# Packing q and k two heads to a strip, and adding the prefix sums before the attended values are turned

## The edit

Of the 128 dims of heads 0 to 7, each head takes 16 rows, two heads to a strip of 32. The four remaining heads stand in a second block, each of them twice. The keys are copied with a row mask, so that the other head of the strip meets zeros; for this the first key block is copied in two versions. q and k are thus made in two rounds, and the scores still multiply 32 rows. The weights of v and of the output are put in the new order of the heads.

The prefix sums are turned by three small products to one value for each row and tile; VectorE adds them to the attended values while it copies them, which ScalarE copied before. Twelve transposes then turn the attended values, after v and not after the second round, and VectorE divides all of a batch at once. The transposes of the normalised rows of batch b + 1 are issued ahead of the last values of batch b. The sums stand in VectorE's order between the two layernorms, ahead of the convolution and behind it; in the last batch they stand behind the placing of the first twelve token tiles.

```diff
+HEAD_OF = [0, 2, 4, 6, 1, 3, 5, 7, 8, 10, 9, 11]
+TWICE = [8, 9, 10, 11, 9, 8, 11, 10]
+Q_OF, K_OF = (0, 0, 1), (2, 4, 3)
+KEY_BLOCKS = 3
...
-        by_token = att_all[:, 0:2, 0:2 * HG * HC4].rearrange("p a (h d) -> p a h d", d=HR)
-        attended = probs[:, 0:NT * D].rearrange("p (a h d) -> p a h d", a=2, d=HD)
+        by_token = att_all.rearrange("p g (t q d) -> p g t q d", t=NT, q=4)
+        attended = probs[:, 0:NT * D].rearrange("p (t g q d) -> p g t q d", g=HG, q=4, d=HD)
...
+                act.wait_ge(pt_done, b + 1)
+                if b > 0:
+                    act.wait_ge(ot_copied, HG * b)
+                nc.scalar.activation(prefT[:].rearrange("p g t -> p (g t)"), misc[:, 480:480 + HG * NT], ACT.Copy
+                                     ).then_inc(pt_copied, 1)
...
-                    if n > PER_GROUP and n % PER_GROUP == 3:
-                        sums(b, n // PER_GROUP - 1)
-                sums(b, HG - 1)
-
-            def sums(b, g):
-
-                act.wait_ge(av_done, NU * b + PER_GROUP * (g + 1))
-                if g == 0 and b > 0:
-                    act.wait_ge(tok_done, 2 * b)
-                nc.scalar.activation(oT[:, g, :], att[g % 2], ACT.Copy).then_inc(ot_copied, 1)
...
-                for r in range(HG):
-                    act.wait_ge(qk_done, HG * b + r + 1)
-                    if b > 0:
-                        act.wait_ge(s_done, NU * b)
-                    nc.scalar.activation(qk[:, 2 * r:2 * r + 2, :].rearrange("p i (h n) -> p i h n", h=2),
-                                         ring[(r + 1) % 2][:, :, :].rearrange("p h (i n) -> p i h n", i=2),
-                                         ACT.Copy).then_inc(qk_copied, 1)
+                by_half = lambda blocks: blocks.rearrange("p i (h n) -> p i h n", h=2)
+                of_bank = lambda bank: bank[:, :, :].rearrange("p h (i n) -> p i h n", i=2)
+                act.wait_ge(qk_done, 2 * b + 1)
+                if b > 0:
+                    act.wait_ge(s_done, NU * b)
+                nc.scalar.activation(by_half(qk[:, 0:2, :]), of_bank(ring[1]), ACT.Copy).then_inc(qk_copied, 1)
+                act.wait_ge(qk_done, 2 * b + 2)
+                if b == 0:
+                    act.wait_ge(s_wa, 16 * len(ATTN))
+                nc.scalar.activation(by_half(qk[:, 2:4, :]), of_bank(ring[0]), ACT.Copy, scale=kmask[:, 0:1]
+                                     ).then_inc(qk_copied, 1)
+                nc.scalar.activation(by_half(qk[:, 4:5, :]), of_bank(ring[0])[:, 0:1, :, :], ACT.Copy,
+                                     scale=kmask[:, 1:2]).then_inc(qk_copied, 1)
                 act.wait_ge(v_done, b + 1)
...
+            def sums(b, g):
+
+                dve.wait_ge(pt_copied, b + 1)
+                dve.wait_ge(av_done, NU * b + PER_GROUP * (g + 1))
+                nc.vector.tensor_tensor(oT[:, g, :].rearrange("p (t n) -> p t n", n=P),
+                                        att[g % 2].rearrange("p (t n) -> p t n", n=P),
+                                        prefT[:, g, :, None].to_broadcast([P, NT, P]), ALU.add).then_inc(ot_copied, 1)
+
...
+                if b > 0:
+                    sums(b - 1, 0)
                 layernorm(lambda i: h_all[:, NT * b + i, :], lambda i: xn[:, i, :])
                 nc.vector.tensor_copy(nz[:, 0:1], xn[:, 0, 0:1]).then_inc(xn_ready, 1)
...
-                elif b < B - 1:
-                    convolve(b + 1)
+                else:
+                    sums(b - 1, 1)
+                    if b < B - 1:
+                        convolve(b + 1)
+                    sums(b - 1, 2)
...
                     choose(0)
                     place(0)
+                    for g in range(HG):
+                        sums(b, g)
...
             def divide(b):
-                for a in range(2):
-                    dve.wait_ge(tok_done, 2 * b + a + 1)
-                    st.then(nc.vector.reciprocal(rden[:, a, :], by_token[:, a, :, HD]))
-                    nc.vector.tensor_tensor(attended[:, a, :, :], by_token[:, a, :, 0:HD],
-                                            rden[:, a, :, None].to_broadcast([P, 2 * HEADS, HD]), ALU.mult
+                dve.wait_ge(tok_done, b + 1)
+                st.then(nc.vector.reciprocal(rden[:].rearrange("p g t q -> p g (t q)"),
+                                             by_token[:, :, :, :, HD].rearrange("p g t q -> p g (t q)")))
+                for g in range(HG):
+                    nc.vector.tensor_tensor(attended[:, g, :, :, :], by_token[:, g, :, :, 0:HD],
+                                            rden[:, g, :, :, None].to_broadcast([P, NT, 4, HD]), ALU.mult
                                             ).then_inc(o_ready, 1)
...
             def project(b):
-                pe.wait_ge(xn_ready, b + 1)
-                if b > 0:
-                    pe.wait_ge(sq_done, NU * b)
-                turned_chunks(ring[0], xn, xt_done)
                 if b == 0:
+                    pe.wait_ge(xn_ready, 1)
+                    turned_chunks(ring[0], xn, xt_done)
                     keep_clock(10, misc)
-                for r in range(HG):
-                    out = ring[(r + 1) % 2]
-                    if r == 0:
-                        pe.wait_ge(xt_copied, 2 * b + 1)
-                    elif r == 1:
-                        pe.wait_ge(xt_copied, 2 * b + 2)
-                    else:
-                        pe.wait_ge(qk_copied, HG * b + 1)
+                for r in range(2):
+                    out = ring[1 - r]
+                    pe.wait_ge(xt_copied, 2 * b + 1 + r)
                     for h in range(2):
                         for i in range(2):
                             nc.tensor.matmul(out[:, h, 2 * P * i:2 * P * i + 2 * P], wqk[:, 0, 2 * r + i, :],
@@ -1284,12 +1296,11 @@
                                                     wqk[rows_of(h), 1, 2 * r + i, :], xT_short[rows_of(h), :],
...
-                    if r == 1 and b > 0:
-                        turn_attended(b - 1)
-                pe.wait_ge(qk_copied, HG * b + 2)
-                by_tile([ring4[0][:, i, 0:D] for i in range(NT)], xT, wv, v_done)
+                pe.wait_ge(qk_copied, KEY_BLOCKS * b + 1)
+                by_tile([ring4[1][:, i, 0:D] for i in range(NT)], xT, wv, v_done)
                 if b > 0:
-                    pe.wait_ge(qk_copied, HG * b + 3)
+                    turn_attended(b - 1)
+                    pe.wait_ge(qk_copied, KEY_BLOCKS * b + 3)
...
+            def prefix_by_dim(b):
+                pe.wait_ge(pre_copied, b + 1)
+                for g in range(HG):
+                    at = 480 + NT * g
+                    last = nc.tensor.matmul(misc[:, at:at + NT], pref[0:NT + 1, P * g:P * g + P], tile_id[0:NT + 1, :],
+                                            start=True, stop=True)
+                last.then_inc(pt_done, 1)
+
             def turn_attended(b):
-                pe.wait_ge(pre_copied, b + 1)
                 pe.wait_ge(ot_copied, HG * (b + 1))
-                for i in range(NT):
-                    at = HG * HC4 * (i % 2)
-                    nc.tensor.matmul(att[i // 2][:, at:at + HG * HC4], sel[:, i, :], pref[:], start=True, stop=False)
-                    for g in range(HG):
-                        last = nc.tensor.matmul(att[i // 2][:, at + HC4 * g:at + HC4 * g + HC4],
-                                                oT[:, g, P * i:P * i + P], pick[:], start=False,
-                                                stop=(g == HG - 1))
-                    if i % 2:
-                        last.then_inc(tok_done, 1)
+                for g in range(HG):
+                    for i in range(NT):
+                        last = nc.tensor.transpose(att[g][:, P * i:P * i + P], oT[:, g, P * i:P * i + P], ident[:])
+                last.then_inc(tok_done, 1)
 
...
             def attend(b):
-                pe.wait_ge(qk_copied, HG * (b + 1))
+                pe.wait_ge(qk_copied, KEY_BLOCKS * (b + 1))
+                prefix_by_dim(b)
...
-                                                    qk[rows, HG + g, P * j:P * j + P], qk[rows, g, P * j:N],
+                                                    qk[rows, K_OF[g], P * j:P * j + P], qk[rows, Q_OF[g], P * j:N],
...
+                    if n == NU and b < B - 1:
+                        pe.wait_ge(sq_done, NU * b + NU - 2)
+                        pe.wait_ge(xn_ready, b + 2)
+                        turned_chunks(ring[0], xn, xt_done)
                     if n > 0:
                         values(n - 2)
...
+    dims_of = lambda heads: np.concatenate([HD * h + np.arange(HD) for h in heads])
+    long_dims, twice, placed = np.arange(P), dims_of(TWICE), dims_of(HEAD_OF)
+    blocks = [a[name][dims].T for name in ("L0_attn_Wq", "L0_attn_Wk") for dims in (long_dims, twice)]
+    o["wqk"] = long_short(np.stack(blocks, 1))
+    o["wv"] = long_short(a["L0_attn_Wv"][placed].T)
+    o["wo"] = long_short(a["L0_attn_Wo"].T[placed])
```

(43 more changed lines are left out.)

## The program it belongs to

```python
def tok(x, w_dw, b_dw, w_pw, b_pw, gamma, beta):      # x: 4 x 1024 x 192
    h = depthwise_conv(x.T, w_dw, taps=7, padding="SAME") + b_dw
    h = relu(w_pw @ h + b_pw)
    h = max_pool(h, 2).T                               # 512 x 192 for each batch
    return layernorm(real(fft2(h)), eps=1e-5) * gamma + beta

def attn(x, Wq, Wk, Wv, Wo):                           # 12 heads of 16 dims
    q, k, v = heads(x @ Wq.T), heads(x @ Wk.T), heads(x @ Wv.T)
    feat = lambda x: concat([1, x / 2, outer(x, x) / (sqrt(2) * 4)])
    q, k = feat(q), feat(k)
    kv = cumsum(k[..., None, :] * v[..., :, None], axis=2)
    num = einsum("bhlD,bhldD->bhld", q, kv)
    den = einsum("bhlD,bhlD->bhl", q, cumsum(k, axis=2)) + 1e-12
    return merge(num / den[..., None]) @ Wo.T

h = tok(x)
h = h + attn(layernorm(h), Wq, Wk, Wv, Wo)
h = h + ffn(layernorm(h))      # 8 experts, one for each token, and a scan over tokens
```

## The kernel as it stood

| what | value |
|---|---|
| median of three runs | 463.86 us |
| the profiled execution, its span | 461.95 us, 460.1 us |
| TensorE busy | 399.7 us, 87% |
| VectorE, ScalarE, GpSimd busy | 255.6, 155.9, 80.4 us |
| mean granted TensorE clock | 0.914 of full |
| chain that ended last, by engine | TensorE 69%, VectorE 12%, ScalarE 5%, another core or an unknown queue 3% |
| reciprocal of 128x24 (L857) | mean 308 ns |
| q and k products with the long rows (L1277) | 96, 26.0 us busy |

### Its profile

How to read it: one execution, slowest core, us unless ns; L and a number is a source line. 1 busy time by engine, 2 the same in 40 slices (tenths; PEclk the granted TensorE clock), 3 DMA queues, 4 the chain that set the end, 5 groups by cost and what they waited for, 6 DMA issues and landing times.

```text
span 460.1 us, 8346 instructions
## 1 busy us (share of the span) xinstructions
PE 399.7 (87%) x2944; PEld 286.3 (62%) x2945; DVE 255.6 (56%) x851; ACT 155.9 (34%) x306; POOL 80.4 (17%) x121
## 2 busy tenths in 40 slices
PE   8998999879998799987998896479799999999173
PEld 4576747338473385733877335359789999998151
DVE  6689323995189951893123261144545565656794
ACT  1010212861218622187231581015333434343000
POOL 1000000440004500043000247400512121211100
PEclk9999899989999999999996699588899999999655
DMA  8877300003000000090000001141161212122404
GB/s 283 290 254 283 91 1 0 1 3 91 1 0 1 2 1 1 1 410 1 2 0 1 1 1 54 52 135 27 57 155 42 60 41 60 40 55 59 141 15 137
DMA packets 26405, 32.85 MB, mean 71 GB/s; under 512 B 13972, under 2 KB 23252, under 8 KB 25796
## 3 DMA queue, kind: packets, MB, share of 16 engines
q1 hardware_dynamic: 22980, 27.68, 19.2%
q0 software_dynamic: 1872, 3.88, 2.5%
q10 hardware_dynamic: 1520, 0.86, 0.7%
HBM read 26.94 MB, written 7.78 MB: 75 GB/s over the span
## 4 chain that ended last, share of the span: by engine, by line
PE 69%; DVE 12%; ACT 5%; issue 4%; another core or an unknown queue 3%; DMA 2%; POOL 2%; DVEq 0%; ACTq 0%; POOLq 0%
PE upper L1506 9%; PE ring L1492 7%; PE ring L1363 7%; PE ring L1277 5%; PE upper L1379 5%; PE ring L1496 4%; ACT probs L615 4%; PE ring L1283 3%; PE upper L1205 2%; POOL probs L558 2%; PE ring L1251 2%; PE ring L1217 2%; PE upper L1331 2%; PE upper L1312 2%
## 5 line engine op out<-in xcount | busy, mean ns | idle before, releaser
L558 POOL TENSOR_SCALAR_AFFINE_SELECT probs<-probs 128x256 f32<-128x256 f32 (+1 forms) x72 | 39.2, 544 | 236.6 <-ACT probs L615 236.5
L700 ACT ACTIVATE probs<-ring,qk 128x128 f32<-128x128 f32 x138 | 38.1, 375 | 61.1 <-PE ring L1496 39.4
L615 ACT ACTIVATE probs<-ring,ones 128x768 f32<-128x768 f32 (+1 forms) x54 | 52.0, 993 | 18.2 <-PE ring L1363 14.0
L1506 PE MATMUL upper<-w,probs 128*128 x276 | 50.4, 334 | 3.2 <-DVE probs L1014 3.2
L1363 PE MATMUL ring<-qk 32*128 32x512 f32 (+3 forms) x276 | 46.0, 527 | 2.8 <-ACT probs L615 2.5
L1506 PEld LDWEIGHTS upper<-w,probs 128*128 128x128 f32 x276 | 45.4, 194 | 4.0 <-issue 3.7
L1379 PE MATMUL upper<-probs,va 128*32 128x512 f32 (+3 forms) x384 | 34.3, 452 | 14.9 <-POOL probs L558 14.9
L745 DVE SCALAR_TENSOR_TENSOR wide<-w,wdw,wide 128x512 f32<-128x512 f32 (+1 forms) x42 | 41.4, 1026 | 0.6
L1363 PEld LDWEIGHTS ring<-qk 32*128 32x128 f32 x276 | 20.9, 198 | 27.1 <-ACT probs L615 20.4
L1492 PE MATMUL ring<-xsT,qk 128*128 128x128 f32 x276 | 37.1, 286 | 0.6 <-ACT xsT L692 0.6
L577 POOL DMA_INDIRECT ffn_by_token<-probs,target x23 | 23.3, 1015 | 77.5 <-DVE probs L1021 70.4
(11 more groups left out here) (301 smaller groups left out, 668.8 us busy)
## 6 DMA issues: line engine op xcount, KB each, us to landing
w<-in_w SPq DMA_DIRECT2D x1, 4608.0 KB, 13.5
w1a<-in_w1a SPq DMA_DIRECT2D x1, 3072.0 KB, 10.4
tokens_by_expert<-in_empty_rows SPq DMA_DIRECT2D x1, 2254.0 KB, 10.9
probs<-tokens_by_expert SPq DMA_DIRECT2D x23, 96.0 KB
w<-in_x SPq DMA_DIRECT2D x4, 512.0 KB, 3.6
w<-in_x SPq DMA_DIRECT2D x8, 256.0 KB, 4.8
w1b<-in_w1b SPq DMA_DIRECT2D x1, 1536.0 KB, 14.1
x_all<-ffn_by_token SPq DMA_DIRECT2D x4, 384.0 KB, 4.8
```

The source lines that it names most:

```text
L558: nc.gpsimd.affine_select(diag, diag, heads + [[1, P]], ALU.is_ge, minus_one, base=0, channel_multiplier=-1).then_inc(p_ready, 1)
L615: nc.scalar.activation(squares(n), score_bank(b, n)[:, :, 0:unit_width(n)], ACT.Square, bias=ones[:, 0:1], scale=0.25).then_inc(sq_done, 1)
L700: nc.scalar.activation(hT[slot][:, c, :], ring[slot][:, c % 2, P * (c // 2):P * (c // 2) + P], ACT.Gelu_apprx_tanh, bias=b1_col[slot][:, c ...
L1506: last = nc.tensor.matmul(att[2][:, 0:D], hT[slot][:, c, :], w2[:, bass.ds((e * HC + c) * D, D)], start=(c == 0), stop=(c == HC - 1))
```

## Forecast, written ahead of the run

TensorE was taken to set the pace between batches. Three seams at about 4 us, batch 0 at 2.7 and copies at 1 gave 15.7; with 1.5 after the last attention, about 17 us faster: 447 us, range 439 to 454.

## Timing with the edit

Run time went down by 4.0%.

The changed kernel took 445.9 us (444.36 to 446.33, 4 runs) and the kernel before 464.55 us (4 runs): ratio 0.9598, 95% interval 0.9532 to 0.9664, 18.65 us faster. The profiled execution took 446.25 us, its span is 444.5 us.

The account below looks back on a forecast made before the run.

Parts of the forecast that it names:

- 2.85 us for a round: Between batches: the third round of q and k products goes from TensorE's chain, saving 2.85 us per seam.
- About 4 us for each of three seams: Between batches: savings of 2.85, 2.4 and 1.5 us less costs of 2.0, 0.3 and 0.5 give about 4 us each.
- The twelve transposes took 1.5 us, not 1.8: Turning the attended values in each seam: twelve transposes should take about 1.8 us instead of 4.20, saving 2.4.
- The early transposes were counted at 1.5 of their 2.1 us: Transposes of normalised rows and their copy, 2.09 us, move into a wait for GpSimd; part shows again, 1.5 us counted.
- The wait for VectorE's last sum, forecast at 0.5 us: In each seam: VectorE's last sum ends at 168.7, TensorE needs it at about 168.2, so it waits 0.5 us.
- About 2 us for the bare division: Between turning and turning back in each seam: one reciprocal and three products lie bare, costing about 2 us.
- the sentence on how the time might end slower: Late sums stall value products; bare division halves TensorE's clock; three seams lose 3 us each beyond gains: 467 us; slower 0.02.
- The three small products that turn the prefix sums, at 0.3 us a batch: Small products for the prefix sums on TensorE, added in each batch: cost about 0.3 us.
- 1 us gained in all from copies taken off ScalarE: Copies taken from ScalarE: perhaps 1 us more gained in all.
- 1.5 us for the stretch after the last attention: After the last attention: turning saves 2 to 3 us, ScalarE's 15.19 us stand may swallow or add; 1.5 us counted.
- Batch 0 at 2.7 us: Batch 0: gains its round of q and k less the prefix products, about 2.7 us.

## Looking back

### Why the prediction was right, and which of its terms were off

It said 447 us, faster by 17; measured were 445.9, faster by 18.65 (ratio 0.9598, 0.9532 to 0.9664). A seam below is the stretch between the last values of one batch's attention and the next pointwise products (or, after batch 2, the product with Wo), in which TensorE projects the next batch and turns the attended values.

**The main cause is as forecast: TensorE sets the pace between two batches, and the packing takes a whole round of q and k products from it.** With the packing undone alone the changed kernel took 453.56 us, 7.7 more, and its trace shows the third round bare, 2.98 us, in all four batches (one seam grew by less, 1.8 us, because a stretch at half clock was missing there): 10.7 us in sum. With the packing alone in the kernel before it took 450.34 against 461.78 us, 11.4 less (ratio 0.9779, 0.9688 to 0.987). By the trace and by this last run that is more than half of the gain, and it does not depend on the other parts. The forecast had 2.85 us for a round.

**The rest is the early transposes and the cheaper turning, less what they cost.** With the transposes of the normalised rows put back the kernel took 452.34 us, 6.4 more; with the old turning put back 447.80, 1.9 more. The three parts sum to 16.0 us. Whether they overlap is not shown: the kernel before had medians of 464.55, 460.12 and 461.78 us in three sets of runs, so the gain itself is known only as 14 to 19 us.

Term by term:

- *About 4 us for each of three seams* was too small: they shrank by 5.6, 5.2 and 5.2. The twelve transposes took 1.5 us, not 1.8. The early transposes were counted at 1.5 of their 2.1 us, on the thought that part would show again before the last values. They fit wholly into TensorE's wait for GpSimd (its last values start 2.64 us after the values ahead of them, 2.67 before). What went with them was also more than their own time: in the kernel before, a half clock at the start of two of the three seams reached into the first q and k products, which took 3.03 and 2.43 us there, against 1.92 in the changed kernel. No term held that. The wait for VectorE's last sum, forecast at 0.5 us, did not occur: the sum ended 0.35 us early.
- *About 2 us for the bare division* was right, 1.8. That it would lower the clock stood only in the sentence on how the time might end slower. It did so in two of three seams: the products behind it, which make the next batch's prefix sums, took 2.45 and 2.71 us where 1.48 is their time at full clock, and the pointwise ones 2.63 and 2.38 where 2.00 is. After the third the clock stayed at 1.00. In the four traces with this bare division of 1.8 us the clock fell behind it in four of twelve seams, and with 1.1 us or nothing bare (three traces) in none of nine; two executions of the same code up to that point had two and none. The Trainium skill names in "TensorE: Matmul & The Clock Gate", Part 1, two states of the clock, half and full, and a third one only where at least three cores of a die run dense products. By that rule, the trace agrees: this kernel runs on one core, and its granted clock was 0.50 from 170 to 172 us, and 1.00 from 168 to 169 and from 174.1 to 176.
- *The three small products that turn the prefix sums, at 0.3 us a batch, and 1 us gained in all from copies taken off ScalarE*: this step failed. They stand bare ahead of the scores for 0.65 us, 1.15 in the last batch. The attention of the four batches took 4.7 us more in all than before, where about 0.2 of net cost had been counted for the two terms together (100.6 us against 95.9; 100.5 and 100.6 in two other traces with the same attention and transposes). The three small products are 3.1 us of that; where the rest goes was not traced. With the old turning put back, and so without these products, the four took 98.4 us. In that run VectorE still made the copies that ScalarE had made, so taking them off ScalarE had given the attention nothing that shows.
- *1.5 us for the stretch after the last attention, since ScalarE's unexplained stand there (15.19 us in the chain of the kernel before) might swallow the gain*: too small. The stretch to the experts' first product took 28.6 us against 32.1. The three traces with the new turning and the scatters (GpSimd's transfers of the tokens to their experts) where they were have 28.5 to 29.4 us there, the three with the old turning (the kernel before, the old turning put back, and the packing alone) 32.1 to 34.2. ScalarE's copy started 6.3 us after its data was ready in the changed kernel and 7.1 us in the one before, so the stand moved along with the earlier work, and in the changed kernel it did not wait for the last scatter. It does come from them, by one run: with the scatters begun after the copy it started 0.04 us after its data.
- *Batch 0 at 2.7 us*, for a round of 2.85 less prefix products of 0.3, is a slip in the sum: that is 2.55. Its projection took 3.0 us less.

The errors partly offset: 4 us too little in the seams and 2 after the last attention, against about 4.5 too much in the attention. That the total is closer than its terms is luck; that the seams would give most of it is not.

### What to carry to other kernels

Where the chain of waits runs from one TensorE instruction to the next, price each of them at its length in the chain. Products whose rows are half padding were paid in full here, and packing them gave back a round of 3 us in each batch, with the other parts of the change and without them. Look for an engine's waits in the same chain and fill them with work that is ready early; that hides the work, and here the clock never fell where the wait left was short. When a step is moved, ask what used to run beside it: turning ahead of v hid the division beside v, and turning behind v laid 1.8 us bare. When stages of two executions are compared, look at the granted clock first: with the same code it made single seams 1.0 and 1.2 us longer in one execution than in another (15.21 and 15.47 us against 14.24).

### What the runs showed of the hardware that was not expected

An idle time of TensorE well under 2 us went before a fall of its clock, and not each time. Just before the last values of a batch it idled 0.5 to 0.7 us in eleven cases of the seven traces, and the granted clock stayed at 1.00; it idled 1.7 to 1.8 us in ten, and the clock fell to 0.50 in six. The same sixteen instructions (by the trace's count) took 0.86 us at a granted clock of 1.00 after an idle time of 0.62 us, with transposes of the next batch placed in the wait, and 1.51 us at 0.50 after one of 1.78. What else decides between the six and the other four is open.

ScalarE stood 4.1 to 7.8 us with its data ready while GpSimd scattered through its own queue, in all six traces that had both at once, and 0.04 us in the one where the scatters began later. Which resource it shares with them is open. The view of the DMA queues of the kernel before, from 270 to 300 us (queue, packets, MB, share of the time of 16 engines), has one transfer of instructions beside the scatters:

```profile
q0 software_dynamic: 576, 1.20, 11.6%
q8 instruction: 1, 0.02, 0.3%
```

The Trainium skill, "Runtime: NRT & Kernel Launch", section "Instruction fetch mechanics", says that each engine's sequencer fetches its next block of instructions through a DMA queue of its own. A fetch that stands behind the scatters would fit, but no run here shows whose instructions that transfer carried, and that packet moved between 281 and 282 us, 14 us before ScalarE went on.
